# A fused transformer layer: the back half of each group one slot earlier, another prologue, and the last expert product behind the attention

## What was changed

Every body has a new list of jobs. `wob` moves from slot 0 of the next body into slot 7 of the group's own, `woa` is spread over slots 5 and 6, and `aback`, the statistics, `xb`, `logit`, `u`, `v` and the steps of the gates come one slot earlier; `wT` moves from slot 6 to 5. `down` moves from slot 7 into slot 0 of the next body, and `yback` from slot 0 to slot 1. `y` gets a buffer of its own instead of sharing that of the gated experts, and `down` is evicted to `wo_part` instead of `aT`. In `tail` the last group's `aback` comes first, then `down` of the group before it, with 10 filler transposes in place of 30. In the prologue the class row comes first, the statistics of the first token tile and the text are made apart from those of the second tile, its weights' loads are ordered anew, and the first product waits for each half of the input by itself.

```diff
@@ -61,30 +61,24 @@
     first, second = {
-        0: (qk[:1] + [("yback", k - 1, 0), ("yback", k - 1, 1)] + qk[1:] + [("wob", k, 0)], [("wob", k, 1)] + v),
-        1: (qk + [("aback", k, 0), ("aback", k, 1)], tok + v),
-        2: (qk, v + [("xb", k, 0), ("xb", k, 1)]),
-        3: (qk + [("logit", k, 0), ("u", k, 0), ("v", k, 0)], [("u", k, 1), ("v", k, 1)] + v),
-        4: (qk + [("u", k, 2), ("v", k, 2)], [("u", k, 3), ("v", k, 3)] + v),
-        5: (v + xf + [("woa", a, 0)] + qk, [("woa", a, 1)]),
-        6: (qk[:1] + [("wT", k, 0)] + qk[1:] + [("mix", k, 0), ("mix", k, 1)],
-            v[:1] + [("mix", k, 2)] + v[1:] + [("mix", k, 3)]),
-        7: (qk + early_tok, v + [("down", k, 0), ("down", k, 1)]),
+        0: (qk + [("aback", k, 0), ("aback", k, 1)], v + [("down", k - 1, 0), ("down", k - 1, 1)]),
+        1: (qk + [("yback", k - 1, 0), ("yback", k - 1, 1)], tok + v[:1] + [("xb", k, 0), ("xb", k, 1)] + v[1:]),
+        2: (qk + [("logit", k, 0), ("u", k, 0), ("v", k, 0)], [("u", k, 1), ("v", k, 1)] + v),
+        3: (qk + [("u", k, 2), ("v", k, 2)], v),
+        4: (qk + [("u", k, 3), ("v", k, 3)], v),
+        5: (v + xf + qk, [("wT", k, 0), ("woa", a, 0)]),
+        6: (qk + [("mix", k, 0), ("mix", k, 1)], v[:1] + [("mix", k, 2)] + v[1:] + [("mix", k, 3), ("woa", a, 1)]),
+        7: (qk + early_tok, v[:1] + [("wob", a, 0)] + v[1:] + [("wob", a, 1)]),
     }[n]
-    if b == LAST and n == 2:
-        second = v
-    if b == LAST and n == 3:
-        first = [("xb", k, 0), ("xb", k, 1)] + first
-    if b == LAST and n == 6:
-        first, second = [], v + [("wT", k, 0)] + [("mix", k, i) for i in range(FT)]
     there = [[j for j in part if j[0] == "tok" or 0 <= j[1] < GROUPS] for part in (first, second)]
...
 BODIES = range(-1, GROUPS)
-TAIL = [("yback", LAST - 1, 0), ("yback", LAST - 1, 1)] + [(kind, LAST, i) for kind, i in (
-    ("wob", 0), ("wob", 1), ("aback", 0), ("aback", 1), ("xb", 0), ("xb", 1), ("u", 0), ("logit", 0), ("v", 0), ("u", 1),
-    ("v", 1), ("u", 2), ("v", 2), ("wT", 0), ("u", 3), ("v", 3), ("mix", 0), ("mix", 1), ("mix", 2), ("mix", 3))]
+TAIL = [("aback", LAST, 0), ("aback", LAST, 1), ("down", LAST - 1, 0), ("down", LAST - 1, 1), ("xb", LAST, 0), ("xb", LAST, 1),
+        ("yback", LAST - 1, 0), ("yback", LAST - 1, 1)] + [(kind, LAST, i) for kind, i in (
+            ("u", 0), ("logit", 0), ("v", 0), ("u", 1), ("v", 1), ("u", 2), ("v", 2), ("wT", 0), ("u", 3), ("v", 3),
+            ("mix", 0), ("mix", 1), ("mix", 2), ("mix", 3))]
 START = [("tok", 0, 0), ("tok", 1, 0), ("xf", 0, 0), ("xf", 0, 1)]
@@ -198,12 +192,12 @@
         wT = sb("wT", [P, COLS], F32R)
+        y = sb("y", [RT, TILES, D])[:]
         act_f = sb("act_f", [P, FT, COLS])
...
         ffn_v = aT
-        y = act_f[:].rearrange("p t c -> p (t c)")[0:RT, 0:TILES * D].rearrange("p (t e) -> p t e", t=TILES)
@@ -266,6 +261,8 @@
+            if i >= first_down:
+                return i - 2
             return i - STAGES if i > STAGES + 3 else i - STAGES - 1
@@ -273,7 +270,7 @@
             else:
-                place = i if i < STAGES else (i - 1) % STAGES
+                place = i if i < STAGES else i - first_down if i >= first_down else (i - 1) % STAGES
                 buffer = act_f[:].rearrange("p t c -> p (t c)") if place == 2 else stage[:, place, :]
@@ -452,11 +449,11 @@
                         pe.wait_ge(piece_split, i + 1)
-                    if i == 0 and kind == "q":
-                        wait_taken(Job("xf", g, 0), Job("xf", g, 1))
-                        if g == 0:
-                            pe.wait_ge(clsT_ready, 1)
+                    if g == 0 and i == 0 and kind == "q":
+                        pe.wait_ge(clsT_ready, 1)
                     for k in range(KD):
+                        if i == 0 and kind == "q":
+                            wait_taken(Job("xf", g, k))
                         mm = three(ps[:, 0:COLS], [w[:, i, which, k, :] for w in Wqkv],
@@ -518,7 +515,7 @@
                             at = D * (t % 2) + P * k
-                            mm = pe.transpose(ps[0:RT, at:at + P], aT[:, k, RT * t:RT * t + RT], ident[:, :])
+                            mm = pe.transpose(ps[0:RT, at:at + P], wo_part[:, k, RT * t:RT * t + RT], ident[:, :])
                 mm.then_inc(dense_done, 1)
@@ -559,10 +556,6 @@
             def tail(g):
-                dense("yback", g - 1, 0)
-                dense("yback", g - 1, 1)
-                dense("wob", g, 0)
-                dense("wob", g, 1)
                 for k in range(KD):
@@ -570,7 +563,9 @@
                     mm.then_inc(dense_done, 1)
-                keep_clock(30)
+                dense("down", g - 1, 0)
+                dense("down", g - 1, 1)
+                keep_clock(10)
                 jobs = [Job("xb", g, i) for i in range(KD)]
@@ -583,7 +578,8 @@
                             mm.then_inc(dense_done, 1)
-                keep_clock(8)
+                dense("yback", g - 1, 0)
+                dense("yback", g - 1, 1)
                 job = Job("u", g, 0)
@@ -617,12 +613,11 @@
             pe.wait_ge(masks_made, 1)
-            keep_clock(10)
+            keep_clock(22)
             pe.wait_ge(ones_ready, 1)
...
             pe.matmul(psS[:, 1, 0:D], ones[:], affine_row[:, 2, :], start=True, stop=True).then_inc(affine_done, 1)
-            keep_clock(6)
             dense("tok", 0, 0)
@@ -637,9 +632,15 @@
             mm.then_inc(clsT_done, 1)
-            keep_clock(32)
-            dense("xf", 0, 0)
-            dense("xf", 0, 1)
+            keep_clock(20)
+            jobs = [Job("xf", 0, i) for i in range(KD)]
+            for t, rows in ((0, xn_tok[0]), (2, xn_text), (1, xn_tok[1])):
+                pe.wait_ge(ln_out["front"], 2 if t == 1 else 1)
+                for i, job in enumerate(jobs):
+                    mm = pe.transpose(psD[:, job.bank, P * t:P * t + P], rows[:, P * i:P * i + P], ident[:, :])
+                    if t == 1:
+                        mm.then_inc(dense_done, 1)
+            keep_clock(8)
             pe.wait_ge(masks_made, 4)
@@ -689,7 +690,7 @@
                 elif kind == "down":
-                    act.copy(aT[:, i, :], ps[:, 0:COLS]).then_inc(taken[job.bank], 1)
+                    act.copy(wo_part[:, i, :], ps[:, 0:COLS]).then_inc(taken[job.bank], 1)
                 elif kind == "logit":
@@ -724,7 +725,7 @@
             def rows_front(g, t):
-                act.wait_ge(ln_shift["front"], g + 1)
+                act.wait_ge(ln_shift["front"], g)
                 w = ln["front"]
@@ -752,9 +755,9 @@
                 act.dma_start(affine_row[:, i, :], row.unsqueeze(0)).then_inc(affine_consts, 16)
-            act.dma_start(Wtok[:, 0:3, :], wtok[:, 0:3, :]).then_inc(wtok_loaded[0], 16)
             act.dma_start(cls32, cls[0].partition_broadcast(BATCH)).then_inc(cls_consts, 16)
             act.dma_start(pos32, pos[0].partition_broadcast(BATCH)).then_inc(cls_consts, 16)
+            act.dma_start(Wtok[:, 0:3, :], wtok[:, 0:3, :]).then_inc(wtok_loaded[0], 16)
             act.wait_ge(masks_made, 4)
@@ -773,17 +776,16 @@
             last.then_inc(clsT_hi, 1)
+            dense("xf", 0, 0)
+            dense("xf", 0, 1)
             piece(1)
             piece(2)
-            rows_front(0, 1)
-            dense("xf", 0, 0)
-            dense("xf", 0, 1)
             for b in BODIES:
...
                     first, second = slot_jobs(b, n)
-                    if back and n == 2 and b < LAST:
+                    if back and n == 1:
                         rows_back(b - 1, (0, 1)).then_inc(ln_out["back"], 1)
@@ -792,7 +794,7 @@
                         piece(split_at[b, n])
-                    if back and n == 5:
+                    if back and n == 4:
                         gate_high_part(b - 1)
@@ -800,20 +802,18 @@
                         dense(*j)
-                        if back and n == 7:
+                        if back and n == 7 and j[0] in ("q", "k"):
                             high_part(b - 1, 2 if j[0] == "q" else 3)
...
                         exp(m + 2)
-                    if back and n == 2 and b == LAST:
-                        rows_back(b - 1, (0, 1)).then_inc(ln_out["back"], 1)
                     if alive(m + 1):
...
                         act.copy(PT[:], psT[0:S, :, 0:COLS]).then_inc(probsT_ready, 1)
-                    if back and n == 4:
+                    if back and n == 3:
                         gate_exp(b - 1)
@@ -844,6 +844,8 @@
                     dve.wait_ge(dense_done, job.number + 1)
+                if kind == "yback":
+                    at_least(dve, stored, 16 * g)
                 if kind == "tok":
@@ -874,7 +876,6 @@
                     dve.wait_ge(tanh_ready, g * FT + i + 1)
-                    at_least(dve, stored, 16 * g)
                     dve.scalar_tensor_tensor(act_f[:, i, :], th[:], 1.0, ps[:, 0:COLS], ALU.add, ALU.mult).then_inc(free, 1)
@@ -1064,42 +1063,57 @@
                     dve.wait_ge(tail_down, t + 1)
```

(97 more changed lines are left out.)

## The computation

```python
h = tok(x)                       # patches @ W + b, class row, + positions, layernorm * gamma + beta: 37 rows
h = concatenate([h, txt], 1)     # + 32 text rows: S = 69 rows per image, 32 images, D = 256
h = h + attention(layernorm(h))  # 16 heads of 64: softmax(q k^T / 8 + bias) v, then @ Wo
h = h + moe(layernorm(h))        # gate logits, best 2 of 8 experts of width 64, softmax of the two

def moe(x):
    logits = x @ gate_w
    topv, topi = top_k(logits, 2)
    w = softmax(topv)
    s = silu(x @ Wu) * (x @ Wv)          # all 8 experts
    return sum over the two experts of w * (s @ Wo)
```

## Baseline

| what | value |
| --- | --- |
| time, median of 3 runs | 539.31 us (539.3 to 540.51) |
| profiled execution: its time | 539.0 us |
| profiled execution: its span | 537.3 us |
| TensorE busy | 516.3 us (96%) |
| VectorE busy | 331.8 us (62%) |
| ScalarE busy | 295.6 us (55%) |
| GpSimd busy | 226.0 us (42%) |
| mean granted TensorE clock | 0.989 of full speed |

### One profiled run, no edit

The page is one execution under the profiler, slowest core; times in us unless marked ns, Lnnn a source line. Parts: engine busy times, 40 slices in busy tenths (PEclk is TensorE's granted clock), DMA queues, the critical chain, the costliest instruction groups (busy, mean ns, idle before and its releaser), DMA issues.

```text
span 537.3 us, 13909 instructions
## 1 busy us (share of the span) xinstructions
PE 516.3 (96%) x5518; PEld 482.8 (90%) x5518; DVE 331.8 (62%) x812; ACT 295.6 (55%) x706; POOL 226.0 (42%) x239
## 2 busy tenths in 40 slices
PE   8799899999999999999999999999999999999885
PEld 5788789999999999999999999999999999988785
DVE  1757766876567764775567764675558664755263
ACT  2347666655636654556645665566645665566222
POOL 4235545453534444344524444444525344334211
PEclk9989999999999999999999999999999999999799
DMA  7414121100011000200011000200010000100000
GB/s 246 138 63 154 56 81 41 61 21 1 2 53 51 11 1 16 79 22 1 1 53 52 12 1 12 82 23 2 1 53 13 1 2 8 36 1 2 7 16 21
DMA packets 13086, 20.14 MB, mean 37 GB/s; under 512 B 1436, under 2 KB 9407, under 8 KB 12991
## 3 DMA queue, kind: packets, MB, share of 16 engines
q1 hardware_dynamic: 12776, 18.80, 11.5%
q10 hardware_dynamic: 246, 0.46, 0.3%
HBM read 15.79 MB, written 4.52 MB: 38 GB/s over the span
## 4 chain that ended last, share of the span: by engine, by line
PE 80%; DVE 8%; POOL 4%; ACT 4%; issue 3%; DMA 1%; DVEq 0%; ACTq 0%; POOLq 0%
PE psD L424 17%; PE psD L426 15%; PE psD L425 14%; PE psC L553 7%; PE psS L533 7%; PE psT L543 5%; PE psD L465 4%; PE psD L441 4%; POOL prob L1242 2%; PE psD L507 1%; DVE sm L1160 1%; PE psD L446 1%; DVE mx L1133 1%; ACT V L686 1%; PE psD L521 1%
## 5 line engine op out<-in xcount | busy, mean ns | idle before, releaser
L1257 POOL TENSOR_TENSOR prob<-prob,rc 69x552 f32<-69x552 f32 x64 | 77.6, 1213 | 138.4 <-DVE rc L1162 135.5
L424 PE MATMUL psD<-XT_hi,Wqkv_hi 128*128 128x276 f32 x384 | 123.4, 321 | 1.8 <-DVE XT_lo L831 1.4
L1242 POOL TENSOR_TENSOR prob<-prob,mx 69x552 f32<-69x552 f32 x64 | 70.8, 1107 | 118.3 <-DVE mx L1133 108.5
L426 PE MATMUL psD<-XT_hi,Wqkv_lo 128*128 128x276 f32 x384 | 112.1, 292 | 0.0
L425 PE MATMUL psD<-XT_lo,Wqkv_hi 128*128 128x276 f32 x384 | 111.5, 290 | 0.0
L1128 DVE TENSOR_TENSOR prob<-psS,bias 69x552 f32<-69x552 f32 x64 | 46.3, 724 | 59.5 <-PE psS L533 59.5
L424 PEld LDWEIGHTS psD<-XT_hi,Wqkv_hi 128*128 128x128 f32 x384 | 72.8, 190 | 7.7 <-issue 1.6
L425 PEld LDWEIGHTS psD<-XT_lo,Wqkv_hi 128*128 128x128 f32 x384 | 72.9, 190 | 0.0
L426 PEld LDWEIGHTS psD<-XT_hi,Wqkv_lo 128*128 128x128 f32 x384 | 72.4, 189 | 0.0
L1160 DVE TENSOR_REDUCE sm<-prob 69x8 f32<-69x552 f32 x64 | 45.9, 718 | 26.0 <-ACT prob L716 25.9
L686 ACT COPY V<-psD 69x512 f32<-69x512 f32 x64 | 37.3, 583 | 25.7 <-PE psD L465 24.5
(11 more groups left out here) (214 smaller groups left out, 1175.6 us busy)
## 6 DMA issues: line engine op xcount, KB each, us to landing
xt<-xp SPq DMA_DIRECT2D x9, 384.0 KB, 3.2
out<-act_f SPq DMA_DIRECT2D x7, 276.0 KB
stage<-wqkv SPq DMA_DIRECT2D x5, 384.0 KB, 3.1
h_res<-h SPq DMA_DIRECT2D x4, 276.0 KB
xt<-h SPq DMA_DIRECT2D x4, 276.0 KB
pos_rows<-posx SPq DMA_DIRECT2D x8, 128.0 KB, 3.0
text<-txt SPq DMA_DIRECT2D x8, 128.0 KB, 2.2
h<-txt SPq DMA_DIRECT2D x8, 128.0 KB
```

What stands on the lines that cost most here:

```text
L424: pe.matmul(out_ap, w[0], x[0], start=first, stop=False)
L426: return pe.matmul(out_ap, w[1], x[0], start=False, stop=last)
L1242: pool.tensor_tensor(pr[:], pr[:], mx[m % 2][:].unsqueeze(2).to_broadcast((S, 2 * GB, S)), ALU.subtract).then_inc(shifted, 1)
L1257: pool.tensor_tensor(pr[:], pr[:], rc[m % 2][:].unsqueeze(2).to_broadcast((S, 2 * GB, S)), ALU.mult).then_inc(probs_ready, 1)
```

## Forecast, written ahead of the run

The prediction took TensorE to bound the middle, and the prologue and tail to set the end. From 539.3 us it took off 1.8 for the prologue and 5 for the tail, giving 532.5 us, range 528.5 to 536.5.

## Measured

The edit cost 3.4% of the run time.

The changed kernel takes 558.62 us (557.14 to 559.8) against 539.32 us before: ratio 1.0341, 95% interval 1.0302 to 1.038. It is 19.3 us slower, and outside the range that was forecast. The four executions lie in two pairs, 557.14 and 557.59, 559.65 and 559.8; the profile is of the one that took 559.65.

What follows compares the result with a forecast made beforehand.

Steps and rivals of the forecast that it cites:

- The change leaves the number of its products as it was, so those bodies have nothing to give.: Middle bodies: TensorE, busy 55.00 of 55 us, is the limit and its product count is unchanged, so no gain was counted.
- The same zero: First group's body: TensorE busy 7.89 of 10 us, but moved work goes to slots 6 and 7, so nothing was counted.
- The rival in the forecast: Seven bodies: VectorE or ScalarE too late, 1.2 us stall each (8.4 us), time 541 us; chance of being slower 0.05.
- The prologue, forecast 1.8 us shorter: Before the first scores: earlier second-tile rows 0.8 us, smaller power 0.5, projection not waiting for both input halves 0.5.
- The second token tile's rows: Prologue: taken from PSUM at 17.72 us behind other VectorE work that would now come before; 0.8 us off.
- The power: Prologue, GpSimd: power for three columns, 1.50 us, becomes one column behind the last tile; 0.5 us off.
- From the end of the power to the first scores: Prologue: the projection no longer waits for both halves of the input; 0.5 us off.
- The tail, forecast 5 us shorter: Kernel's end: expert product and yback move behind the attention's transposes back, part given back; net 4 to 6 us, taken as 5.
- the two products that left: Tail: expert product (24 matmuls, 5.5 us) and yback (0.8 us) no longer stand before the attention's transposes back.
- 12 matmuls: Tail: a quarter of the output projection moves into that stretch, costing an estimated 1.5 to 2.8 us.

## Review

### Why the prediction was wrong

**Main cause.** VectorE comes late to the scores in slots 3 and 4 of every middle body, and TensorE waits for a PSUM bank that VectorE frees only at the end of that lateness. The change puts the gates' steps and the token rows at the ends of slots 2 and 3, ahead of the next slot's bias addition, which then starts 2.23 and 3.01 us after its scores instead of 0.96 and 1.21. Exp, the tanh behind it on ScalarE and the eviction of the expert product `u` all follow late, and TensorE, which runs in order over three banks, stands: 15.5 us in 12 waits in those six bodies. A second hole of 6.1 us comes in slot 5, where the output projection no longer stands between the input's transposes and the projection that reads them. In the six bodies the two holes are 20.6 us (15.5 and 5.1) of the 25.8 that they lost; other waits in body 1 are 2.3 us and a stretch at 1.2 GHz is 1.5. Putting three things back (that projection in front, the gates' steps a slot later, the token rows in the middle of slot 2) took the time from 558.62 to 534.66 us, 24 us, with the rest of the new order kept. Bodies 1 to 6 are then at 370.9 us, still 5.6 above the kernel before.

**"The change leaves the number of its products as it was, so those bodies have nothing to give."** This was the step that failed. It is true that nothing could be gained there, but it was used as if nothing could be lost: the sum had no term for the middle, and the rival that had one got a chance of 0.05. The same zero stood for the first group's body, which took 6.0 us more. Bodies 1 to 6 went from 365.3 to 391.1 us, +25.8, more than everything that was won elsewhere. A TensorE busy for 55.00 of 55 us says that every other engine was just in time under the old order, not that it has slack under another. Before, the second eviction of `u` in slot 4 of body 3 ended at 244.68 us, and the product that takes its bank started at 244.74; that could be read from the timeline and was not.

**The rival in the forecast, steps a slot earlier that VectorE or ScalarE can't deliver in time.** It had the right mechanism and too small a price: 1.2 us in each of seven bodies, against 4.3 us in each of the six (25.8 / 6). Two things made it larger. The slots themselves changed: a pair of expert products, 1.5 us of TensorE, left slot 3 and another left slot 4, and the gate logits left slot 3. Where it doesn't wait, TensorE needs 6.25 us for slot 3 (with the token rows put back), against 8.9 before, while VectorE's busy time did not shrink (6.4 us in slot 3 as before, 6.8 instead of 5.5 in slot 4); no run parts this from the rest. And VectorE's own steps became longer, because they now fall beside GpSimd's products: a product in the gates' ranking (`earlier`) 930 ns instead of 303, the beta step of the token rows 1135 instead of 484, the rank's sum of two 788 instead of 348 (the text rows' step became shorter, 800 instead of 1207). Moving two of GpSimd's four gating products away, with VectorE's list untouched, took the kernel to 548.81 us and bodies 1 to 6 from 391.1 to 383.0. With 1.5 us of the clock taken out that is 6.5 us, so about a quarter of what these bodies lost hangs on that part of the overlap; two of the four long steps stayed long in that run, and what they cost was not measured apart. The Trainium skill, GPSIMD Engine Reference, Key points, says that GpSimd shares its SBUF interfaces with VectorE and contends with VectorE instructions that have two SBUF inputs or run in a 2-port mode; the lengths here agree.

**How the causes add up.** The output projection put back in front took 1.4 us off the time and the gates a slot later 5.2, both together 15.9. In a middle body at 2.4 GHz the same edits gave 1.1, 0.9 and 2.5 us of 65.2, so the two are nearly a sum; the surplus is the hole in slot 5, which over the kernel grows from 6.1 to 9.5 us when only the gates come later, and which the projection then covers as well. What made the first edit look small is TensorE's clock: with the projection alone put back the mean granted clock was 0.973 to 0.981, in the changed kernel 0.991 to 0.994. In one window of 10 us in body 2 it was 0.66, and a slot of 7.15 us took 10.18, just after TensorE had stood 1.63 us. The Trainium skill, TensorE: Matmul & The Clock Gate, What's actually happening, says that the array falls to half its clock when it has been idle and comes back after being busy. The profiles agree in that the clock falls behind a wait, but at the same wait in most bodies it stayed at 2.4 GHz; why it fell in some is open.

**What was not the cause.** The expert products' place within their slot: behind the transposed probabilities instead of ahead of them, with all else as changed, the kernel took 560.0 us and the wait for the bank grew to 17.3 us.

**The prologue, forecast 1.8 us shorter.** The first scores start at 27.56 us instead of 29.70, 2.1 us earlier, but the nearness is partly luck. The second token tile's rows, for which 0.8 us was taken off, come 0.7 us later (18.46 instead of 17.72). The power went from 1.50 to 0.71 us, where 0.5 was counted. From the end of the power to the first scores it is 5.1 us instead of 6.2, where 0.5 was counted, and some 0.7 us of that is the clock: seven matmuls before took 0.23 us each there, and 0.13 after. Nor is 27.56 us typical: in the profiles of six variants that all have this new prologue the first scores start at 24.5 to 25.2 us. There the first token product's matmuls took about 0.22 us each; in this pair they took 0.40 us before and 0.44 after. Why was not followed up.

**The tail, forecast 5 us shorter.** Right in direction and too small: from the last scores to the end it is 8.1 us less. The way from the last transposed probabilities to the attention's transposes back shrank by 7.2 us (15.6 to 8.4), where the sum took 6.3 for the two products that left and then gave back 12 matmuls; the way to those probabilities shrank by 1.1 us, and the statistics' stretch grew by 0.2 us. A part of it is the clock: it is 1.00 (2.4 GHz) from 510 to 540 us here, where before it was 0.74 from 500 to 510 us and most of the expert product ran at 1.2 GHz (0.23 us a matmul). So about 10 us were won at the two ends, and nearly 31 lost between.

### What to carry to other kernels

A TensorE without a hole is no proof of slack in the others: before steps are moved between slots, read for each slot how long after its scores the first dependent VectorE operation starts, and how long before its next use each PSUM bank is freed. When products leave a slot, its other engines' lists have to leave too, and something must stand between a transpose and the product that reads its eviction. If VectorE's steps are moved, look at what GpSimd does at that time; a move can make them two or three times as long.

### What the runs showed of the hardware

The same VectorE instruction on operands in SBUF took 303 ns with little GpSimd work beside it and 930 ns in the midst of such work (92x192, two tensors), 484 and 1135 ns (128x256 with a per-row scale and a second tensor), 401 and 1207 ns (128x256, one tensor); each long one ended 0.15 to 0.3 us behind the end of a GpSimd instruction. The bias addition from PSUM and the sums and maxima over 552 elements stayed at 0.72 us throughout. That one-tensor step was already 1207 ns in the kernel before, at the end of slot 3 beside the probabilities' product: so a step of this kind could be seen to be long before anything was moved.
